# A pipeline of graph layers on one core: eight stages of a slot placed anew over its eight steps

## The chip, the cores and the metric

The kernel runs on one core of one Trainium2 chip. The metric is the device time of one execution in microseconds, of which the median over three runs is given. One further execution was recorded by the hardware profiler; every row below comes from it.

## The reference

The input x is 128 graphs of 64 nodes with 256 features; adj is the 0/1 matrix of each graph.

```python
h = jnp.maximum(_layernorm(x), 0.0)
x = x + L0(h, adj)                       # three layers of attention and FFN
h = jnp.maximum(_layernorm(x), 0.0)
x = x + L1(h, adj)                       # a linear map, and biases picked by labels
# L0, for each of three layers l:
    si = x @ attn_w[l, :d];  sj = x @ attn_w[l, d:]
    scores = si[:, :, None] + sj[:, None, :] + attn_b[l]
    scores = jnp.where(scores >= 0, scores, 0.2 * scores)
    attn = softmax(jnp.where(mask, scores, -jnp.inf))
    h = layernorm(x + attn @ x, g1[l], beta1[l])
    ff = gelu(h @ W1[l] + b1[l]) @ W2[l] + b2[l]      # 256 -> 1024 -> 256
    x = layernorm(h + ff, g2[l], beta2[l])
# L1:
    out = feature + einsum('bni,doi->bno', feature, weights)
    out = out + take(bias, graph).sum(axis=2)
```

## The kernel before, in words

The 8192 rows are cut into 16 groups of 512 rows (four tiles of 128 rows, two graphs in each). One group in one of the three layers is a unit, so there are 48 units. Four groups form a team; the units of a team go through layer 0, then 1, then 2, so that twelve slots make one turn, and four turns the whole. In a slot j each engine works on several units at once, each at another stage: `now` (unit j) is in its feed-forward part, `w` (j + 1) in its mixing and first layer norm, `s` (j + 2) in its attention scores, `v` (j - 1) in its second layer norm, `a2` and `a3` (j - 2, j - 3) in the last layer norm and the last map if they end a group, and `e` (j + 3) in the entry if it starts one.

A slot has eight steps, c = 0 to 7, one per chunk of 128 hidden columns. In each step PE makes the first product of chunk c (`first_product`, L905: six matmuls of 512 columns, since each float32 operand is split into a high and a low half in float16) and a second product of an earlier chunk (`second_product`, L913: twelve of 256 columns, three steps behind). ACT applies Gelu (L574) and writes the high half (L578); DVE writes the low half, act_lo (L856). A first product writes one of two PSUM banks and waits for the Gelu of the chunk two before it. All the other stages are hung into fixed steps by `if c == ...`, in the same way in the program of each engine. No scheduler orders anything: each engine runs its own list, and semaphores hold an instruction, with all behind it on its engine, until what it reads is written and what it overwrites is read.

The stages that the change touches, by their lines before:

- p is turned on PE (L955) out of `expd` into bank `ps_t`; ACT copies its high half (L588), DVE the low one, pt_lo (L735).
- The mixing (PE, L977) multiplies p with x_hi (ACT, L603) and x_lo (POOL, L496) into `ps_a`; DVE adds x and scales (u, L757), takes statistics (L702, L709 to L712), POOL makes the reciprocal root and a product (L456, L458, called u's scale), and ACT writes h over u in halves (L561, L607).
- h is turned (PE, L932) into `ps_s` and `ps_t`; ACT copies ht (L567) and DVE ht_lo (L813). The next unit's first product waits for both.
- hb is h times g1 plus a row, two passes of POOL (L500, L506); y (DVE, L769) adds it to the second product, its own statistics and scale follow, ACT writes xn (L621), and POOL's four passes L523 and L527 make the next layer's xs, or x2 in the last layer.
- Scores: eight dot products on DVE (L729, called dots), diag (POOL, L477), the spread matmul (PE, L987), score, leaky, max and shift on DVE (L777 to L786), the exponential on ACT (L616), its sum and reciprocal on DVE (L806, L808). ACT loads a table of functions ahead of the exponential and another ahead of the next Gelu.
- At a group's end: one-hot rows of the labels (DVE, L801), the counts (PE, L1024), last_n (ACT, L637) and its turn (PE, L932; L595 and L747 behind it), the last map (PE, L1001 and L1003) and the result (DVE, L830), which is stored.

All DMA issues are on SP. The weights are prepared in the prologue and the first turn (w_lo: L672, L678).

## Time and profile before

| | us |
|---|---|
| median of three runs | 1596.05 |
| lowest and highest | 1594.24, 1596.11 |
| the profiled execution's own time | 1595.42 |
| its span, first to last instruction | 1593.6 |
| mean granted clock of TensorE | 0.944 |

How it is read: a timeline row has the start in microseconds from the span's start, the duration, the engine, the line, the operation, what it writes and reads, and in brackets the idle time of its engine ahead of it with what ended it. The duration of merged rows (x2, x4) reaches from the first start to the last end. A window row adds up each engine's busy time in a stretch. "Issue" is idle time for which the profile shows no releaser.

### The profile page before, as it was taken

How to read it: one execution, taken by the hardware profiler on the slowest of the kernel's cores; microseconds unless marked ns; L12 is line 12 of the kernel's file. 1: busy time of each engine (PE TensorE's matmuls, PEld its weight loads, DVE VectorE, ACT ScalarE, POOL GpSimd, SP SyncE). 2: the span in 40 equal slices, each digit the busy share in tenths (PEclk: the TensorE clock that was granted, in tenths of full speed). 3: DMA queues.
4: the chain of work that ended last, by engine and by line, in shares of the span. 5: the costliest groups of instructions: out<-in, count | busy, mean ns of one | idle time of the engine just before them, and what ended most of it. 6: DMA issues, size and time to landing. Idle time of an engine off the chain costs nothing.

```text
span 1593.6 us, 27480 instructions
## 1 busy us (share of the span) xinstructions
PE 1357.1 (85%) x8960; PEld 924.5 (58%) x8960; DVE 1354.9 (85%) x3608; ACT 1072.2 (67%) x1725; POOL 853.0 (54%) x675
## 2 busy tenths in 40 slices
PE   4788878887889988888888989889798899898996
PEld 4556656554556656655555656556465566565664
DVE  6988787879999888789999888878999987887875
ACT  3667766776766766768666767758776667677662
POOL 3445544565644654656555546547655446456552
PEclk9899999999989999999999999989999999999998
DMA  7100100011100100001110010001101000000111
GB/s 238 44 1 1 40 1 1 19 37 51 37 21 15 44 1 2 1 21 31 37 39 21 26 32 1 1 1 37 49 26 34 14 15 1 1 1 4 31 41 60
DMA packets 42337, 42.87 MB, mean 27 GB/s; under 512 B 10801, under 2 KB 38481, under 8 KB 42193
## 3 DMA queue, kind: packets, MB, share of 16 engines
q1 hardware_dynamic: 42192, 41.09, 8.3%
q8 instruction: 74, 1.21, 0.3%
q14 instruction: 71, 0.57, 0.1%
HBM read 32.69 MB, written 8.39 MB: 26 GB/s over the span
## 4 chain that ended last, share of the span: by engine, by line
PE 40%; DVE 24%; ACT 17%; issue 16%; POOL 1%; DMA 1%; DVEq 0%; ACTq 0%; SPq 0%; POOLq 0%
PE ps_h L909 14%; PE ps_f L922 14%; DVE act_lo L856 5%; PE ps_a L977 5%; ACT y L621 4%; ACT act L574 3%; DVE stage L801 3%; DVE stats L702 3%; DVE ht L813 3%; ACT L574 3%; ACT L616 2%; DVE dots_junk L729 2%; ACT expd L616 1%; PE ps_a L1001 1%; DVE u L757 1%
## 5 line engine op out<-in xcount | busy, mean ns | idle before, releaser
L909 PE MATMUL ps_h<-ht,w_hi 128*128 128x512 f16 x1536 | 459.6, 381 | 20.4 <-DVE ht L813 13.6
L922 PE MATMUL ps_f<-w_hi,act_hi 128*128 128x256 f16 x1536 | 429.8, 280 | 7.6 <-DVE y L769 5.0
L922 PE MATMUL ps_f<-w_lo,act_hi 128*128 128x256 f16 x1536 | 428.2, 279 | 0.0
L922 PE MATMUL ps_f<-w_hi,act_lo 128*128 128x256 f16 x1536 | 427.4, 278 | 0.0
L574 ACT ACTIVATE act<-ps_h,b_f 128x512 f32<-128x512 f32 x384 | 261.6, 681 | 216.0 <-PE ps_h L909 209.4
L856 DVE SCALAR_TENSOR_TENSOR act_lo<-act,act_hi 128x512 f16<-128x512 f32 x384 | 380.8, 1005 | 10.7 <-ACT act_hi L578 6.1
L456 POOL TENSOR_TENSOR rstd<-var,half 128x4 f32<-128x4 f32 x128 | 153.1, 1196 | 375.8 <-DVE neg_mean L712 375.8
L909 PE MATMUL ps_h<-ht,w_lo 128*128 128x512 f16 x768 | 291.6, 380 | 0.0
L578 ACT ACTIVATE act_hi<-act 128x512 f16<-128x512 f32 x384 | 242.1, 630 | 27.7 <-ACT act L574 0.8
L909 PEld LDWEIGHTS ps_h<-ht,w_hi 128*128 128x128 f16 x1536 | 148.6, 98 | 129.6 <-issue 16.5
L977 PE MATMUL ps_a<-x_hi,pt 128*128 128x256 f16 x384 | 97.4, 337 | 119.8 <-issue 118.0
L922 PEld LDWEIGHTS ps_f<-w_hi,act_hi 128*128 128x128 f16 x1536 | 154.2, 100 | 58.2 <-issue 9.1
L922 PEld LDWEIGHTS ps_f<-w_lo,act_hi 128*128 128x128 f16 x1536 | 154.3, 100 | 41.8
L922 PEld LDWEIGHTS ps_f<-w_hi,act_lo 128*128 128x128 f16 x1536 | 153.8, 100 | 21.2
L500 POOL TENSOR_TENSOR hb<-u,g_r 128x1024 f32<-128x1024 f32 x48 | 113.1, 2357 | 84.1 <-ACT u L607 84.0
L603 ACT ACTIVATE x_hi<-xs 128x1024 f16<-128x1024 f32 x48 | 50.7, 1057 | 154.4 <-PE ps_a L977 154.4
L977 PEld LDWEIGHTS ps_a<-x_hi,pt 128*128 128x128 f16 x384 | 45.5, 119 | 147.9 <-issue 134.3
L477 POOL TENSOR_TENSOR diag<-delta,s_ij 128x256 f32<-128x256 f32 x48 | 29.5, 614 | 189.1 <-DVE s_ij L729 186.4
L909 PEld LDWEIGHTS ps_h<-ht,w_lo 128*128 128x128 f16 x768 | 75.3, 98 | 92.0 <-issue 2.4
L813 DVE SCALAR_TENSOR_TENSOR ht<-ps_s,ht 128x512 f16<-128x512 f32 x48 | 32.8, 683 | 110.1 <-ACT ht L567 110.1
L506 POOL TENSOR_TENSOR hb<-hb,c_r 128x1024 f32<-128x1024 f32 x48 | 117.6, 2449 | 0.2
L729 DVE CUSTOM_DVE_ANT_0 dots_junk<-xs,attn_r,attn_b_r 128x256 f32<-128x256 f32 x192 | 108.6, 566 | 2.4 <-issue 2.3
(112 smaller groups left out, 2539.6 us busy)
## 6 DMA issues: line engine op xcount, KB each, us to landing
x_in<-in_x SPq DMA_DIRECT2D x16, 512.0 KB, 4.9
stage<-in_x SPq DMA_DIRECT2D x16, 512.0 KB, 3.9
out<-stage SPq DMA_DIRECT2D x32, 256.0 KB, 2.2
stage<-in_w SPq DMA_DIRECT2D x6, 1024.0 KB, 9.0
adjt_in<-in_adj_t SPq DMA_DIRECT2D x32, 128.0 KB, 2.6
adj_in<-in_adj SPq DMA_DIRECT2D x16, 128.0 KB, 3.8
attn_r<-in_attn_w SPq DMA_DIRECT2D x1, 768.0 KB, 5.2
stage<-in_wl SPq DMA_DIRECT2D x1, 512.0 KB, 3.7
```

What stands on the lines that cost most here:

```text
L456: nc.gpsimd.tensor_tensor(rstd[:, ln, :], var[:, ln, :], half[:, :], ALU.pow).then_inc(done, 1)
L500: nc.gpsimd.tensor_tensor(hb[w.j % 2][:, :, :], h[:, :, :], rows_of(g1_r, w.p), ALU.mult).then_inc(hg_ready, 1)
L506: nc.gpsimd.tensor_tensor(hb[w.j % 2][:, :, :], hb[w.j % 2][:, :, :], rows_of(c1_r, w.p), ALU.add).then_inc(hb_ready, 1)
L574: nc.scalar.activation(act32[:, c % RING, :], ps_h[c % 2][:, :], ACT.Gelu, bias=b1_f[:, now.p, c:c + 1], scale=1.0 / (SA * SW)).then_inc(a ...
L578: nc.scalar.activation(act_hi[:, c % RING, :], act32[:, c % RING, :], ACT.Copy, scale=SA).then_inc(act_hi_ready, 1)
L621: nc.scalar.activation(xn[:, r, :], y[:, r, :], ACT.Identity, bias=shift[:, LN_Y, r:r + 1], scale=rstd[:, LN_Y, r:r + 1]).then_inc(xn_read ...
L729: nc.vector.tensor_tensor_reduce(dots_junk[:, i, :], xs[s.j % 3][:, r, :], attn_r[:, s.p, i, :], 1.0 / SA, attn_b_r[:, s.p:s.p + 1] if i = ...
L813: nc.vector.scalar_tensor_tensor(out=ht[w.j % 2][:, 1, k, :], in0=ps_k[k][:, :], scalar=SA, in1=ht[w.j % 2][:, 0, k, :], op0=ALU.mult, op1 ...
L856: nc.vector.scalar_tensor_tensor(out=act_lo[:, chunk % RING, :], in0=act32[:, chunk % RING, :], scalar=SA, in1=act_hi[:, chunk % RING, :], ...
L909: mm = nc.tensor.matmul(ps_h[c % 2][:, :], a[:, v.p, k, c * P:(c + 1) * P], ht[v.j % 2][:, b, k, :], start=(k == 0 and n == 0), stop=(k == ...
L922: mm = nc.tensor.matmul(ps_f[r // 2][:, r % 2, :], a[:, c % RING, r * P:(r + 1) * P], b[:, v.p, c, :], start=(c == 0 and r % 2 == 0 and n ...
L977: mm = nc.tensor.matmul(ps_a[r // 2][:, r % 2, :], pt[:, a, r, :], b[:, r, :], start=(n == 0), stop=(n == 2))
```

## The change

No computation is added or removed. Stages go to other steps of the slot, in the programs of all engines:

- p is turned in step 7 of the slot before, behind the second product; its copies are the first thing of step 0 on ACT and the last of step 0 on DVE. The mixing stands at the end of step 1.
- The spread and the scores go one step later (PE 3, DVE 4); the exponential is in step 5 of ACT behind xn, which is now split over steps 4 and 5; the sum is in step 7 of DVE. x_hi goes to step 2 of ACT, and h is written in one piece in step 3.
- ht_lo stands first in step 6 of DVE. The second products of PE now stand between the first product and most of the other stages.
- POOL does x_lo ahead of u's scale, and both passes over hb last.
- The counts go to step 0 of PE; last_n is turned in two parts, in steps 1 and 3, both through `ps_t`; the last map goes to steps 5 and 6, the result to steps 6 and 7.

```diff
@@ POOL
                 if a2.ends():
                     pool.wait_ge(last_var, g * 2 + 2)
+                    wait(pool, last_norm, g * R)
                     scale_and_shift(LN_LAST, last_rstd, g * 2 + 1)
-                if w.there():
-                    pool.wait_ge(u_var, w.done(2, 2))
-                    scale_and_shift(LN_U, u_rstd, w.done(2, 1))
                 if s.there():
                     pool.wait_ge(x_hi_ready, s.done(1, 1))
                     wait(pool, mixed, s.done(2))
                     nc.gpsimd.tensor_tensor(x_lo[:, :, :], xs[s.j % 3][:, :, :], x_hi[:, :, :], ALU.subtract).then_inc(x_lo_ready, 1)
+                if w.there():
+                    pool.wait_ge(u_var, w.done(2, 2))
+                    scale_and_shift(LN_U, u_rstd, w.done(2, 1))
...
+                if w.there():
+                    pool.wait_ge(h_ready, w.done(R, R))
+                    wait(pool, y_ready, upto(v, 2))
+                    nc.gpsimd.tensor_tensor(hb[w.j % 2][:, :, :], h[:, :, :], rows_of(g1_r, w.p), ALU.mult).then_inc(hg_ready, 1)
@@ ACT
-                    if c == 1 and s.there():
+                    if c == 2 and s.there():
...
                         nc.scalar.activation(x_hi[:, :, :], xs[s.j % 3][:, :, :], ACT.Copy).then_inc(x_hi_ready, 1)
-                    if c == 4 and s.there():
+                    if c in (4, 5) and v.there():
+                        act.wait_ge(y_rstd, v.done(2, 2))
+                        for r in HALVES[c - 4]:
+                            nc.scalar.activation(xn[:, r, :], y[:, r, :], ACT.Identity, bias=shift[:, LN_Y, r:r + 1],
+                                                 scale=rstd[:, LN_Y, r:r + 1]).then_inc(xn_ready, 1)
-                    if c == 4 and s.there():
+                    if c == 5 and s.there():
                         act.wait_ge(shift_ready, s.done(1, 1))
@@ DVE
+                    if c == 0 and w.there():
+                        dve.wait_ge(pt_hi_ready, w.done(1, 1))
+                        nc.vector.tensor_tensor(pt[:, 1, :, :].rearrange("p r i -> p (r i)"), ps_t[:, :],
+                                                pt[:, 0, :, :].rearrange("p r i -> p (r i)"), ALU.subtract).then_inc(pt_lo_ready, 1)
-                    if c == 3 and s.there():
+                    if c == 4 and s.there():
                         dve.wait_ge(spread, s.done(1, 1))
-                    if c == 6 and s.there():
+                    if c == 7 and s.there():
                         dve.wait_ge(exp_ready, s.done(2, 2))
-                    if c in (5, 6) and a3.ends():
+                    if c in (6, 7) and a3.ends():
@@ PE
+                    if c == 0 and a3.ends():
+                        pe.wait_ge(onehot_ready, g * 2 + 2)
+                        wait(pe, result_ready, g * 2 - 1)
+                        for l in range(LABELS // 2):
+                            mm = nc.tensor.matmul(ps_counts, pick[:, l, :], onehot[:, l, :],
+                                                  start=(l == 0), stop=(l == LABELS // 2 - 1))
...
+                    if c in (1, 3) and a3.ends():
...
+                        turn(last_n, k, ps_t, r_turned)
+                    if c == 3 and s.there():
+                        nc.tensor.matmul(ps_s[:, 0:R * N], blocks[:, :], diag[:, :, :].rearrange("p r n -> p (r n)"),
+                                         start=True, stop=True).then_inc(spread, 1)
+                    if c < FFN_LAG and v.there():
+                        second_product(v, c + C - FFN_LAG)
+                    if c >= FFN_LAG and now.there():
+                        second_product(now, c - FFN_LAG)
                     if c == 1 and w.there():
                         pe.wait_ge(pt_hi_ready, w.done(1, 1))
...
+                    if c == 5 and w.there():
+                        for k in range(K):
+                            turn(h, k, ps_k[k], h_turned)
-                        for r in HALVES[c - 3]:
+                        for r in HALVES[c - 5]:
+                    if c == 7 and s.there():
+                        pe.wait_ge(exp_ready, s.done(2, 2))
+                        wait(pe, ht_lo_ready, upto(w, K))
+                        for r in range(R):
+                            mm = nc.tensor.transpose(ps_t[:, r * P:(r + 1) * P], expd[:, r, :], ident[:, :])
```

The order of POOL in one ordinary slot of the last turn, before (diag to the last pass over xs; `u` is h there, `y` is xn):

```order
L477 TENSOR_TENSOR diag<-delta,s_ij 128x256
L456 TENSOR_TENSOR rstd<-var,half 128x4
L458 TENSOR_TENSOR shift<-neg_mean,rstd 128x4
L496 TENSOR_TENSOR x_lo<-xs,x_hi 128x1024
L500 TENSOR_TENSOR hb<-u,g_r 128x1024
L456 TENSOR_TENSOR rstd<-var,half 128x4
L458 TENSOR_TENSOR shift<-neg_mean,rstd 128x4
L506 TENSOR_TENSOR hb<-hb,c_r 128x1024
L523 TENSOR_TENSOR xs<-y,g_r 128x512
L527 TENSOR_TENSOR xs<-xs,beta_r 128x512
L523 TENSOR_TENSOR xs<-y,g_r 128x512
L527 TENSOR_TENSOR xs<-xs,beta_r 128x512
```

and in the changed kernel:

```order
L477 TENSOR_TENSOR diag<-delta,s_ij 128x256
L493 TENSOR_TENSOR x_lo<-xs,x_hi 128x1024
L456 TENSOR_TENSOR rstd<-var,half 128x4
L458 TENSOR_TENSOR shift<-neg_mean,rstd 128x4
L456 TENSOR_TENSOR rstd<-var,half 128x4
L458 TENSOR_TENSOR shift<-neg_mean,rstd 128x4
L517 TENSOR_TENSOR xs<-y,g_r 128x512
L521 TENSOR_TENSOR xs<-xs,beta_r 128x512
L517 TENSOR_TENSOR xs<-y,g_r 128x512
L521 TENSOR_TENSOR xs<-xs,beta_r 128x512
L525 TENSOR_TENSOR hb<-u,g_r 128x1024
L528 TENSOR_TENSOR hb<-hb,c_r 128x1024
```

x_lo has gone ahead of the first root (u's scale); the second root (y's) follows it directly; the two hb passes have gone from among these to the end, behind the xs passes.

The order of ACT from h's first half to the table load ahead of the Gelu of step 5, before (`u` is h):

```order
L561 ACTIVATE u<-u,shift,rstd 128x256 x2
L574 ACTIVATE act<-ps_h,b_f 128x512
L578 ACTIVATE act_hi<-act 128x512
L607 ACTIVATE u<-u,shift,rstd 128x256 x2
L574 ACTIVATE act<-ps_h,b_f 128x512
L578 ACTIVATE act_hi<-act 128x512
L616 ACT_TABLE_LOAD
L616 ACTIVATE expd<-shifted,ln_sp 64x4x64 x2
L574 ACT_TABLE_LOAD
```

and in the changed kernel from h to the Gelu of step 6 (`y` is xn):

```order
L603 ACTIVATE u<-u,shift,rstd 128x256 x4
L575 ACTIVATE act<-ps_h,b_f 128x512
L579 ACTIVATE act_hi<-act 128x512
L609 ACTIVATE y<-y,shift,rstd 128x256 x2
L575 ACTIVATE act<-ps_h,b_f 128x512
L579 ACTIVATE act_hi<-act 128x512
L609 ACTIVATE y<-y,shift,rstd 128x256 x2
L618 ACT_TABLE_LOAD
L618 ACTIVATE expd<-shifted,ln_sp 64x4x64 x2
L568 ACTIVATE ht<-ps_s 128x512
L568 ACTIVATE ht<-ps_t 128x512
L575 ACT_TABLE_LOAD
L575 ACTIVATE act<-ps_h,b_f 128x512
```

The exponential with its table load has gone from step 4 to the end of step 5, behind both halves of xn; ht's copies stand between it and the second table load, which is now ahead of the Gelu of step 6.

The order of DVE at the start of a slot, before, from the act_lo of chunk 7 (it stands between the two halves of the dots) to u:

```order
L856 SCALAR_TENSOR_TENSOR act_lo<-act,act_hi 128x512
L729 ISA dots_junk,s_ij<-xs,attn_r,attn_b_r 128x256
L729 ISA s_ij 128x1
L729 ISA dots_junk,s_ij<-xs,attn_r 128x256
L729 ISA s_ij 128x1
L729 ISA dots_junk,s_ij<-xs,attn_r,attn_b_r 128x256
L729 ISA s_ij 128x1
L729 ISA dots_junk,s_ij<-xs,attn_r 128x256
L729 ISA s_ij 128x1
L735 TENSOR_TENSOR pt<-ps_t,pt 128x512
L856 SCALAR_TENSOR_TENSOR act_lo<-act,act_hi 128x512
L757 SCALAR_TENSOR_TENSOR u<-ps_a,inv_sum,xs 128x256 x4
```

and in the changed kernel, from the act_lo of chunk 6 to the first dot of the second half:

```order
L847 SCALAR_TENSOR_TENSOR act_lo<-act,act_hi 128x512
L725 ISA dots_junk,s_ij<-xs,attn_r,attn_b_r 128x256
L725 ISA s_ij 128x1
L725 ISA dots_junk,s_ij<-xs,attn_r 128x256
L725 ISA s_ij 128x1
L725 ISA dots_junk,s_ij<-xs,attn_r,attn_b_r 128x256
L725 ISA s_ij 128x1
L725 ISA dots_junk,s_ij<-xs,attn_r 128x256
L725 ISA s_ij 128x1
L847 SCALAR_TENSOR_TENSOR act_lo<-act,act_hi 128x512
L853 TENSOR_TENSOR pt<-ps_t,pt 128x512
L725 ISA dots_junk,s_ij<-xs,attn_r,attn_b_r 128x256
```

pt's low half stands behind the first half of the dots and one act_lo, where it stood behind both halves.

## Rows read from the trace of the kernel before

**Rows 1.** The page: busy time and share of the span; groups of instructions.
```profile
PE 1357.1 (85%) x8960; PEld 924.5 (58%) x8960; DVE 1354.9 (85%) x3608; ACT 1072.2 (67%) x1725; POOL 853.0 (54%) x675
...
L574 ACT ACTIVATE act<-ps_h,b_f 128x512 f32<-128x512 f32 x384 | 261.6, 681 | 216.0 <-PE ps_h L909 209.4
L856 DVE SCALAR_TENSOR_TENSOR act_lo<-act,act_hi 128x512 f16<-128x512 f32 x384 | 380.8, 1005 | 10.7 <-ACT act_hi L578 6.1
...
L578 ACT ACTIVATE act_hi<-act 128x512 f16<-128x512 f32 x384 | 242.1, 630 | 27.7 <-ACT act L574 0.8
```

**Rows 2.** Windows by slots: length, busy us (instructions) by engine, clock, DMA.
```profile
core 0: us, PE busy (x) PEld busy (x) DVE busy (x) ACT busy (x) POOL busy (x), PEclk, DMA share, GB/s
533.21:559.94 26.73, 24.28 (x172) 16.80 (x170) 22.76 (x63) 19.12 (x31) 14.31 (x12) 1.00 0.20 55
589.26:617.26 28.00, 24.29 (x171) 16.82 (x171) 24.04 (x63) 20.26 (x33) 15.50 (x13) 1.00 0.01 1
533.21:735.86 202.65, 177.13 (x1193) 121.37 (x1190) 167.21 (x457) 142.74 (x227) 112.48 (x87) 0.96 0.05 15
1297.90:1497.40 199.50, 177.27 (x1193) 121.79 (x1191) 163.83 (x435) 140.80 (x223) 112.63 (x85) 0.96 0.02 6
106.80:356.40 249.60, 209.03 (x1361) 142.54 (x1362) 200.97 (x530) 171.12 (x270) 132.31 (x101) 0.92 0.05 16
735.86:775.96 40.10, 29.00 (x178) 18.26 (x179) 39.58 (x98) 25.55 (x43) 24.79 (x21) 0.91 0.17 50
```

**Rows 3.** The list of waits: total us, times, longest.
```profile
PE ps_a L977 <- issue: 118.0, 34, 7.1
```

**Rows 4.** Timeline of PE: start, us, line, tiles, [idle before <-releaser].
```profile
589.26 0.60 PE L909 MATMUL ps_h<-ht,w_hi 128*128 128x512 f16 x2 [0.57 <-DVE ht L813]
...
590.56 0.60 PE L955 MATMUL ps_t<-ident,expd 128*128 128x128 f32 x4
...
592.31 0.59 PE L909 MATMUL ps_h<-ht,w_hi 128*128 128x512 f16 x2
...
596.71 0.27 PE L977 MATMUL ps_a<-x_hi,pt 128*128 128x256 f16 x1 [2.94 <-issue]
...
617.26 0.60 PE L909 MATMUL ps_h<-ht,w_hi 128*128 128x512 f16 x2 [0.77 <-DVE ht L813]
...
770.22 3.61 PE L1024 MATMUL ps_a<-stage,pick 128*48 128x512 f16 x8 [5.80 <-DVE stage L801]
```

**Rows 5.** Timeline of DVE, first turn and the same slot.
```profile
170.31 2.29 DVE L678 SCALAR_TENSOR_TENSOR w_lo<-stage,w_hi 128x1024 f16<-128x1024 f32 x1
...
588.93 3.45 DVE L856 SCALAR_TENSOR_TENSOR act_lo<-act,act_hi 128x512 f16<-128x512 f32 x2
...
595.92 0.68 DVE L735 TENSOR_TENSOR pt<-ps_t,pt 128x512 f16<-128x512 f32 x1
...
600.69 0.69 DVE L856 SCALAR_TENSOR_TENSOR act_lo<-act,act_hi 128x512 f16<-128x512 f32 x1
```

**Rows 6.** Timeline of POOL, the same slot.
```profile
590.24 1.60 POOL L527 TENSOR_TENSOR xs<-xs,beta_r 128x512 f32<-128x512 f32 x1
...
602.03 1.02 POOL L456 TENSOR_TENSOR rstd<-var,half 128x4 f32<-128x4 f32 x1 [5.33 <-DVE neg_mean L712]
...
603.28 2.13 POOL L496 TENSOR_TENSOR x_lo<-xs,x_hi 128x1024 f16<-128x1024 f32 x1
606.83 2.36 POOL L500 TENSOR_TENSOR hb<-u,g_r 128x1024 f32<-128x1024 f32 x1 [1.42 <-ACT u L607]
```

**Rows 7.** Timeline of ACT, the same slot.
```profile
598.21 1.06 ACT L603 ACTIVATE x_hi<-xs 128x1024 f16<-128x1024 f32 x1 [2.98 <-PE ps_a L977]
...
603.36 1.09 ACT L561 ACTIVATE u<-u,shift,rstd 128x256 f32<-128x256 f32 x2 [1.12 <-POOL shift L458]
...
608.08 1.28 ACT L616 ACT_TABLE_LOAD   x1
...
613.06 2.06 ACT L621 ACTIVATE y<-y,shift,rstd 128x256 f32<-128x256 f32 x4
...
615.51 0.58 ACT L567 ACTIVATE ht<-ps_t 128x512 f16<-128x512 f32 x1
```

143 lines of the change are left out of this document (53 added, 90 removed).

## The prediction

> **What bounds the kernel now.** I read the page first, then the slots one by one (a slot reaches from one unit's first FFN matmul to the next unit's), then the list of waits, then one slot on four engines. The page shows no engine full: PE and DVE at 85%, ACT at 67%, POOL at 54% [rows 1]. So the bound must differ by place, and the slots say how [rows 2]. Seven ordinary slots (j = 3 to 9) of the second turn take 202.65 us, 28.95 each (the third turn's are alike), the same seven of the last turn 199.50, 28.5 each; in the one at 589.26, with the clock at 1.00, PE is busy for 24.29 of 28.00 us. Eight slots of the first turn take 249.60, 31.2 each. Where a group of rows ends as well (j = 10, 11, 0, 1) a slot is of another kind: 40.10 us with DVE busy for 39.58. There DVE sets the pace; in the ordinary ones PE waits for something. The list of waits says where: 118.0 us in 34 waits ahead of the mixing matmuls [rows 3].
>
> One ordinary slot, counted from its first matmul at 589.26 [rows 4]: first product, turn of p, second product, first product again, and at 4.5 PE stands still for 2.94 us; the mixing starts at 7.45 and the next slot at 28.0, 20.55 behind it. What ends the pause is DVE [rows 5]: two act_lo took 3.45 us together, where one alone shows 0.69; behind them come eight dots and another act_lo, and only then pt_lo, at 6.66 to 7.35. POOL is adding to xs during those act_lo, until 591.84 [rows 6]. Behind the mixing ACT is nearly without a gap from h at 14.1 to ht at 26.3 [rows 7], with the ht_lo pair of DVE and the next first product right behind. So an ordinary slot is **M + 20.55**, M being the start of the mixing; to be shorter it needs an earlier M or a shorter path behind it. The clock comes on top: the slots at 533.21 and 589.26 ran at 1.00, the seven together at 0.96 [rows 2]. At 28.0 for a full clock, the 0.95 us that are left of 28.95 are what those slots pay in which it fell to its lower level after the pause.
>
> **The change, part by part.** All durations are of this one trace. A first product is 1.30; a second one streams as many columns and is taken the same; with the turn of p it is 1.75, so that turn is 0.45 [rows 4]. Gelu 0.68 and act_hi 0.63 are 1.35 as a pair with the handoff [rows 1]. On DVE eight dots and an act_lo are 3.6 from start to start, 1.5 for four dots and 0.6 for act_lo or pt_lo [rows 5].
>
> *Mixing and p.* The turn of p leaves step 0 for the end of the step 7 before it, and the mixing goes behind the second product of step 1. PE can start the mixing at 4 x 1.3 = 5.2, where before it stood ready at 4.5; nothing is lost by that as long as pt_lo comes later. On DVE pt_lo stands behind four dots instead of eight: 1.5 off M.
>
> *The seam.* The two passes over hb, 2.36 us each [rows 6], go from the middle of the slot to behind the xs passes, so that they fall where one slot meets the next. There DVE wants act_lo and dots, and an act_lo that meets a POOL pass waits for its end [rows 5, 6]. I walk it, with S the start of h: xn's halves end at S+4.6 and S+7.0, POOL's four xs passes of 1.3 at S+9.8, the first hb pass at S+12.2; act_lo 5 waits for that and ends at S+12.9; the second hb pass holds until S+15.3, with row_sum and its reciprocal (0.9) beside it; act_lo 6 ends at S+15.9, four dots at S+17.4, act_lo 7 and pt_lo at S+18.7. If DVE is not let in between the two hb passes, act_lo 5 ends at 15.4, row_sum and act_lo 6 follow by 16.9, and M and T are 0.7 later. If POOL held DVE nowhere, M would be the 5.2 of PE.
>
> A rule stands against this move: the Trainium skill, SBUF — State Buffer, section "SBUF: two separate sides", says that a DVE instruction with two SBUF inputs and a GpSimd one exclude each other for the whole instruction. The long act_lo of this trace agree with it. By the rule alone the sum would be the one with the waits; without it the one at 5.2.
>
> *x_lo ahead of u's scale.* x_hi goes from step 1 to step 2, and POOL does x_lo (2.13) ahead of the root for u (1.02) [rows 6]. Before, that root began 5.3 behind the mixing and h 6.65 behind it [rows 4, 6, 7]. Now the first product of step 2 ends at M+2.6, its Gelu pair at M+4.05, x_hi (1.06) at M+5.1, x_lo at M+7.3, the root and its small product at M+8.6: S = **M+8.7**, a loss of 2.05.
>
> *ACT behind S.* Before, h, two pairs, table load, exp, table load, a pair, xn and ht, 13.9 to the next slot. Now the pair of step 3 lies ahead of h, and in a row stand: h 2.17, pair 1.35, half of xn 1.03, pair 1.35, half of xn 1.03, table load 1.28, exp 1.05, ht 1.05, table load 1.28, Gelu 0.68 [rows 1, 7] (exp is what is left between the table load at 608.08 and xn at 613.06 once a second load and a pair are off). That is 12.3. The next first product waits for this last Gelu, whose bank it needs; ht_lo ends at S+11.0. With a handoff **T = S+12.4 = M+21.1**.
>
> *The loop closes.* M = S+18.8-T = **6.4**, against 7.45, and T is 27.5 to 27.6, against 28.0 at the same clock. PE's idle time splits in three pieces (1.2 ahead of the mixing, 1.5 and 1.0 at the end) where it was one of 2.94 and a small one, so I take the clock's 0.95 as gained too; no row shows just these pauses, and the end of this guess on the other side is that the 0.95 stays. In the first turn a pass for w_lo, 2.29 on DVE [rows 5], lies at the seam once a slot: 29.2.
>
> *Ordinary slots.* 14 from 28.95 to 27.6: 19; 7 from 28.5: 6; in the first turn 249.6 to 8 x 29.2 and 2 for its slot j = 9, 235.6: 14. Together **-39 us**.
>
> *Slots where a group ends.* The counts leave step 7, where PE stood for 5.80 us for the one-hot rows and then took 3.61 for eight matmuls [rows 4], for step 0, behind a first product. DVE was busy for 39.58 of 40.10 us there and keeps its work [rows 2], so by its row there is 0.5 to gain, and by PE's 5.80, once a turn. Against it: in j = 11 and 0 POOL's x passes wait for the result of the group before, whose halves DVE now makes in steps 6 and 7, and behind them now come 4.7 us of hb, and only then the next slot's input scale, which holds ACT in step 1, and diag, which holds the spread: up to 10 us a turn (both hb passes in two slots). Between ends of -6 and +10 I take **-3** a turn, -9 for three, since PE is certain to get ahead of the one-hot rows and the loss needs DVE to be faster than POOL there. At the end of the program the two turns of last_n go one after the other through ps_t, with a copy and a subtraction between: 0.6 + 0.7 and 0.9 of matmuls, **+3**, bounds 0 and 7.
>
> Sum: -39 - 9 + 3 = -45 off the profiled execution's own 1595.4 (span 1593.6): 1550.4. The median of the runs stands 0.6 above that execution: **1551 us**.
>
> **Rivals.** *A, slower: the gain at M fails, the loss behind it stays.* If the dots too meet POOL passes at the seam, M stays at 7.45, and with x_lo ahead of u's scale and a table load ahead of the last Gelu the slot is 7.45 + 21.1 = 28.55; with a pause as long as now the clock's 0.95 stays, 29.5. That is +12 and +7 for the 14 and the 7 slots (0.55 and 1.0 each, rounded down) and little for the first turn; the end-of-group slots pay both hb passes in two slots a turn, up to +28. With +3 at the end: 1615 to 1645, 1620 as the middle of the likelier part. It decides from M = 6.9 on with the clock as it is, from 7.85 with a full clock. For it: act_lo has 380.8 us in 384, where 0.69 each would be 265 [rows 1, 5], so DVE meets POOL often already. Against: four dots in front of pt_lo are certain to go, and POOL makes no more passes than before.
>
> *B, much faster: DVE is not held at the seam.* The slot at 533.21 took 26.73 [rows 2] although nothing in it was made shorter. With M = 5.2, T is 26.3: 29 slots by 1.3 are 38 less than my sum, 1513. Against it: by the walk POOL's passes end later than now.
>
> *C, no change.* The lower clock stays although the pauses are shorter (+27), and the end-of-group slots lose instead of gain (+18): 1596. Within 0.2%, 3 us, is about what a measurement of this kernel can tell from no change.
>
> That the change does not do what it says is no rival: the orders ahead show each move.
>
> **The numbers.** My forecast, with 1520 to 1590 as its own range, 0.52; B 0.18; C 0.08; A 0.22. The range 1512 to 1606 takes in B and reaches into A. Faster 0.52 + 0.18 = 0.70, within 0.2% 0.08, slower 0.22.
>
> **What would show it.** Right: the wait ahead of the mixing falls from 118 us to some 40; in an ordinary slot at a full clock the mixing starts 6.4 in; a new idle piece of PE ahead of the first product is ended by ACT's Gelu; on POOL u's root starts right behind x_lo; ordinary slots take 27 to 28 us with a clock of 1.00; the wait for the one-hot rows is gone, with DVE still over 90% busy in j = 10. Wrong: ordinary slots above 28.5 with the mixing behind 7 us (A), PE waiting for POOL's diag or DVE for hb in j = 0 and 1 (A's second half), or slots near 26 us (B).

## The result, and the profile after

The change made the kernel **slower**: a median of 1636.51 us (1634.24 to 1637.13) against 1595.99 for the kernel before on the same chip, a ratio of 1.0254 [1.0236, 1.0272]. The forecast was 1551, the range 1512 to 1606: wrong in sign, and outside.

Cut at the first matmul of each first product, the two profiled executions compare as follows (us; "group end" means the five slots j = 10, 11, 0, 1, 2 that one turn spends with ending and entering groups; lines after are those of the changed kernel).

| stretch | before | after | difference | forecast |
|---|---|---|---|---|
| up to slot 2 | 106.8 | 102.8 | -4.0 | 0 |
| first turn, eight slots | 249.6 | 245.3 | -4.3 | -14 |
| seven ordinary slots, turns 2, 3, 4 | 202.6, 202.6, 199.5 | 199.1, 199.6, 198.6 | -7.4 | -25 |
| group end, three times | 176.8, 179.7, 179.7 | 190.6, 192.6, 190.0 | +37.0 | -9 |
| last slot but one | 28.7 | 27.3 | -1.4 | 0 |
| last slot and end of program | 67.5 | 86.6 | +19.1 | +3 |
| span | 1593.6 | 1632.4 | +38.8 | -45 |

So the ordinary slots did get shorter, by a third of what was forecast, and more than that was lost where groups end. The windows of the same cut, of the changed kernel (length, busy us of each engine with instructions, granted clock, DMA share, GB/s); the first row is the first turn, the next three are ordinary slots, then a slot j = 10, the four slots behind it, and the end:

```profile
102.79:348.07 245.28, 207.80 (x1360) 138.72 (x1361) 194.56 (x530) 171.53 (x270) 132.31 (x101) 0.94 0.06 17
538.65:737.78 199.13, 175.41 (x1192) 119.26 (x1189) 165.39 (x454) 143.19 (x225) 112.83 (x86) 0.97 0.05 16
564.81:594.08 29.27, 25.97 (x171) 17.48 (x171) 23.16 (x64) 20.47 (x32) 16.13 (x13) 0.94 0.00 1
594.08:621.71 27.63, 24.40 (x171) 16.71 (x171) 23.94 (x63) 20.44 (x32) 15.62 (x12) 1.00 0.00 1
737.78:772.41 34.63, 26.96 (x171) 17.66 (x171) 29.05 (x81) 24.17 (x40) 21.71 (x19) 0.90 0.17 51
772.41:930.41 158.00, 131.90 (x856) 85.54 (x857) 139.59 (x352) 100.60 (x163) 75.69 (x61) 0.95 0.07 22
1545.84:1632.44 86.60, 61.95 (x358) 36.52 (x355) 46.42 (x112) 28.48 (x50) 27.48 (x23) 0.84 0.13 43
```

The ordinary slot at a full clock takes 27.63, as forecast; its neighbour falls to 0.94 and takes 29.27. In j = 10 DVE is busy for 29.05 of 34.63 (84%, where the forecast wanted over 90%), before for 39.58 of 40.10 [rows 2].

The list of waits of the changed kernel (total us, times, longest):

```profile
DVE ht L786 <- ACT ht L568: 207.8, 49, 5.9
...
PE ps_f L918 <- DVE y L754: 103.6, 41, 5.1
ACT u L603 <- POOL shift L458: 101.2, 48, 4.2
POOL x L517 <- DVE stage L821: 97.6, 8, 14.2
...
PE ps_t L927 <- DVE pt L853: 41.2, 12, 7.4
PE ps_a L992 <- issue: 39.3, 32, 4.8
```

The wait ahead of the mixing fell from 118.0 [rows 3] to 39.3, as forecast, and a new one of 103.6 us stands in its place: PE waits for y. In the kernel before that wait had 5.0 us in 4 times, DVE's wait for ht 110.1, ACT's for u's scale 26.7, POOL's for the result (the store's tile `stage`, L830, here L821) 33.0.

One ordinary slot from its first matmul at 594.08, PE:

```profile
594.08 0.61 PE L905 MATMUL ps_h<-ht,w_hi 128*128 128x512 f16 x2
...
599.67 0.27 PE L992 MATMUL ps_a<-x_hi,pt 128*128 128x256 f16 x1 [0.21 <-issue]
...
608.13 0.28 PE L918 MATMUL ps_f<-w_hi,act_hi 128*128 128x256 f16 x1 [2.66 <-DVE y L754]
```

DVE in the same slot:

```profile
598.89 0.68 DVE L853 TENSOR_TENSOR pt<-ps_t,pt 128x512 f16<-128x512 f32 x1
...
605.73 1.68 DVE L707 TENSOR_SCALAR var<-mv 128x4 f32<-128x4 f32 x1
607.33 0.16 DVE L708 TENSOR_SCALAR neg_mean<-mv 128x4 f32<-128x4 f32 x1
607.40 1.27 DVE L754 SCALAR_TENSOR_TENSOR y<-ps_f,hb 128x512 f32<-128x512 f32 x2
...
619.20 0.69 DVE L786 SCALAR_TENSOR_TENSOR ht<-ps_s,ht 128x512 f16<-128x512 f32 x1 [3.34 <-ACT ht L568]
```

POOL, and then ACT, in the same slot:

```profile
605.01 2.37 POOL L493 TENSOR_TENSOR x_lo<-xs,x_hi 128x1024 f16<-128x1024 f32 x1 [2.87 <-ACT x_hi L598]
607.56 1.02 POOL L456 TENSOR_TENSOR rstd<-var,half 128x4 f32<-128x4 f32 x1 [0.18 <-DVE neg_mean L708]
```

```profile
608.89 2.07 ACT L603 ACTIVATE u<-u,shift,rstd 128x256 f32<-128x256 f32 x4 [2.39 <-POOL shift L458]
...
617.50 1.04 ACT L618 ACTIVATE expd<-shifted,ln_sp 64x256 f32<-64x256 f32 x2
618.57 0.60 ACT L568 ACTIVATE ht<-ps_s 128x512 f16<-128x512 f32 x1
```

The mixing starts 5.6 into the slot (6.4 forecast), h 9.2 behind it (8.7 forecast), the next slot 22.0 behind it (21.1 forecast). What the forecast did not have is the row at 608.13. The second product of step 3 is the first of a new unit and overwrites the banks `ps_f`, from which y is still to be read. y stands on DVE behind u, its statistics and `var`, and a `var` of four elements a row takes 1.68 us, since POOL's x_lo runs from 605.01 to 607.38. The same move of x_lo so delays two things: u's root starts behind it, and DVE, with y behind it, is held too.

It is at this pause that the clock falls. Of the seven slots from 538.65 on three ran at 0.94 (j = 4, 6, 8), and in each the granted clock went to 0.50, the lower of its two levels, just before the end of PE's wait for y: at 578.98, 637.01 and 695.03, where PE went on at 579.15, 637.37 and 695.23.

### The profile page after: what moved, and what is told of

The parts are those of the page before. It is cut to its first block, busy times and chain, and to the rows that moved or that the text cites. A ratio compares the mean times of both kernels' runs of the same rounds, so it can differ in the third digit from the quotient of the medians.

```text
span 1632.4 us, 27483 instructions
## 1 busy us (share of the span) xinstructions
PE 1366.0 (84%) x8960; PEld 914.0 (56%) x8960; DVE 1337.6 (82%) x3608; ACT 1081.7 (66%) x1725; POOL 853.1 (52%) x675
## 4 chain that ended last, share of the span: by engine, by line
DVE 34%; PE 25%; issue 18%; ACT 18%; POOL 3%; DMA 1%; DVEq 0%; ACTq 0%; SPq 0%; POOLq 0%
PE ps_f L918 10%; PE ps_h L905 10%; DVE act_lo L847 8%; DVE stats L698 6%; ACT y L609 4%; DVE u L742 4%; DVE dots_junk L725 4%; ACT L618 3%; ACT act L575 3%; DVE stage L799 2%; ACT ht L568 2%; PE ps_a L992 2%; DVE y L754 2%; DVE ht L786 2%; POOL rstd L456 2%
## 5 line engine op out<-in xcount | busy, mean ns | idle before, releaser
L918 PE MATMUL ps_f<-w_hi,act_hi 128*128 128x256 f16 x1536 | 430.9, 281 | 103.9 <-DVE y L754 103.6
L905 PE MATMUL ps_h<-ht,w_hi 128*128 128x512 f16 x1536 | 473.6, 391 | 13.1 <-ACT act L575 9.8
L847 DVE SCALAR_TENSOR_TENSOR act_lo<-act,act_hi 128x512 f16<-128x512 f32 x384 | 372.3, 975 | 10.0 <-ACT act_hi L579 5.4
L905 PE MATMUL ps_h<-ht,w_lo 128*128 128x512 f16 x768 | 298.3, 388 | 0.0
L456 POOL TENSOR_TENSOR rstd<-var,half 128x4 f32<-128x4 f32 x128 | 136.2, 1064 | 198.7 <-DVE neg_mean L708 198.5
L493 POOL TENSOR_TENSOR x_lo<-xs,x_hi 128x1024 f16<-128x1024 f32 x48 | 110.7, 2306 | 120.1 <-ACT x_hi L598 120.0
L603 ACT ACTIVATE u<-u,shift,rstd 128x256 f32<-128x256 f32 x192 | 99.6, 589 | 101.2 <-POOL shift L458 101.2
L477 POOL TENSOR_TENSOR diag<-delta,s_ij 128x256 f32<-128x256 f32 x48 | 42.5, 886 | 220.4 <-DVE s_ij L725 217.2
L905 PEld LDWEIGHTS ps_h<-ht,w_lo 128*128 128x128 f16 x768 | 76.9, 100 | 96.5 <-issue 10.2
L528 POOL TENSOR_TENSOR hb<-hb,c_r 128x1024 f32<-128x1024 f32 x48 | 125.2, 2609 | 3.8
L517 POOL TENSOR_TENSOR xs<-y,g_r 128x512 f32<-128x512 f32 x64 | 86.4, 1350 | 66.8 <-ACT y L609 66.8
L609 ACT ACTIVATE y<-y,shift,rstd 128x256 f32<-128x256 f32 x192 | 103.7, 588 | 14.9 <-POOL shift L458 14.9
```

Of the source, the lines that this page charges most:

```text
L456: nc.gpsimd.tensor_tensor(rstd[:, ln, :], var[:, ln, :], half[:, :], ALU.pow).then_inc(done, 1)
L493: nc.gpsimd.tensor_tensor(x_lo[:, :, :], xs[s.j % 3][:, :, :], x_hi[:, :, :], ALU.subtract).then_inc(x_lo_ready, 1)
L528: nc.gpsimd.tensor_tensor(hb[w.j % 2][:, :, :], hb[w.j % 2][:, :, :], rows_of(c1_r, w.p), ALU.add).then_inc(hb_ready, 1)
L603: nc.scalar.activation(h[:, r, :], u[:, r, :], ACT.Identity, bias=shift[:, LN_U, r:r + 1], scale=rstd[:, LN_U, r:r + 1]).then_inc(h_ready, 1)
L609: nc.scalar.activation(xn[:, r, :], y[:, r, :], ACT.Identity, bias=shift[:, LN_Y, r:r + 1], scale=rstd[:, LN_Y, r:r + 1]).then_inc(xn_read ...
L847: nc.vector.scalar_tensor_tensor(out=act_lo[:, chunk % RING, :], in0=act32[:, chunk % RING, :], scalar=SA, in1=act_hi[:, chunk % RING, :], ...
```

## The experiments

Theory 1, after the result: at group ends DVE stands still for ht with the one-hot rows queued behind it. Theory 2: x_lo ahead of u's scale is what lengthens the slot. Theory 3: y comes too late for PE's banks. Theory 4: POOL's passes over hb, now last, hold the entry and the scores at group ends. Rivals stand in each expectation. Line numbers are those of the run named; the times are medians, the ratios against the kernel before. Where the three group ends are added up, they take 536.2 us in the kernel before and 573.2 in the changed one.

**e1, one-hot rows ahead of ht_lo.** In step 6 of DVE the loop with `ht_lo` (L784 to L788) is moved behind the one-hot rows:

```diff
-                    if c == 6 and w.there():
...
                     if c in (5, 6) and a2.ends():
...
                         one.then_inc(onehot_ready, 1)
+                    if c == 6 and w.there():
+
+                        for k in range(K):
+                            dve.wait_ge(ht_hi_ready, w.done(K, k + 1))
...
```

> The changed kernel, with DVE's second half of the one-hot rows ahead of ht_lo in step 6, as it was before. Theory 1 (the loss of 10 to 14 us a turn in the end-of-group slots is that DVE, the pacing engine there, now stands 3.2 to 5.1 us a slot for ht with the one-hot rows queued behind that wait): three to four such waits a turn go down by about 2.3 us each, the time falls by 15 to 30 us, to 1607 to 1622. Theory 2 (the loss is POOL, which waits 13.5 and 14.2 us for the result of the group before and then has x, hb, the input scale and diag to do in a row): the time stays within 5 us of 1636.

1619.11, 1.0151 [1.0133, 1.0170]: 17 us less than the changed kernel: the three group ends take 561.4, about 4 less each, and the end of the program 9 less. Theory 1 holds, for a part.

**e2, hb as before.** POOL's two passes over hb go back to either side of y's root:

```diff
                     scale_and_shift(LN_U, u_rstd, w.done(2, 1))
+                if w.there():
+                    pool.wait_ge(h_ready, w.done(R, R))
+                    wait(pool, y_ready, upto(v, 2))
+                    nc.gpsimd.tensor_tensor(hb[w.j % 2][:, :, :], h[:, :, :], rows_of(g1_r, w.p), ALU.mult).then_inc(hg_ready, 1)
                 if v.there():
...
                     scale_and_shift(LN_Y, y_rstd, v.done(2, 1))
+                if w.there():
+                    pool.wait_ge(hg_ready, w.done(1, 1))
+                    nc.gpsimd.tensor_tensor(hb[w.j % 2][:, :, :], hb[w.j % 2][:, :, :], rows_of(c1_r, w.p), ALU.add).then_inc(hb_ready, 1)
```

> The changed kernel, with POOL's two hb passes back where they were (the multiply ahead of y's root, the add behind it, both ahead of the xs passes). Theory 2: hb is made during the 13 to 14 us in which POOL waited for the result, so j = 0 and 1 are some 4.7 us shorter each and the end of the program 5 us: 1636 - 3 x 9.4 - 5 = 1603. Theory 1: at most 5 us are gained in these slots. In the ordinary slots y's root comes behind the hb multiply again, and as the chain of the changed kernel runs through y's root, each may be up to 2 us longer there: +0 to +50.

1664.65, 1.0431 [1.0407, 1.0455]: 28 us more. The group ends gained 1 to 4 each and the end 7.6, but seven ordinary slots took 212.7 instead of 199.1. In them xn starts 6.1 us behind h instead of 3.9, since y's root now stands behind an hb pass, and the turn of p waits 3.3 us a slot for ht. Theory 4 had a right place, this cure for it is wrong, and the loss is more than the expectation allowed (1653 at most).

**e3, u's scale first.** On POOL:

```diff
+                if w.there():
+
+                    pool.wait_ge(u_var, w.done(2, 2))
+                    scale_and_shift(LN_U, u_rstd, w.done(2, 1))
                 if s.there():
...
                     nc.gpsimd.tensor_tensor(x_lo[:, :, :], xs[s.j % 3][:, :, :], x_hi[:, :, :], ALU.subtract).then_inc(x_lo_ready, 1)
-                if w.there():
-
-                    pool.wait_ge(u_var, w.done(2, 2))
-                    scale_and_shift(LN_U, u_rstd, w.done(2, 1))
```

> The changed kernel, with u's root and product ahead of x_lo on POOL, as before. My prediction's step (h starts at M+8.7 because x_lo of 2.13 us stands in front, and the slot is bound by ACT from h on): an ordinary slot is up to 2 us shorter, 29 slots, 1580 to 1600. Rival (the chain goes through y, whose root is what ACT waits for behind h): h starts 2 us earlier and the slot is the same, within 5 us of 1636.

1590.53, 0.9975 [0.9958, 0.9992]: 46 us less than the changed kernel, the largest gain of any single edit to it. The seven ordinary slots take 192.0, the first turn's eight 235.2, the three group ends 561.4, as in e1. Windows of e3, one ordinary slot and the seven, and the list of waits:

```profile
551.12:578.60 27.48, 24.60 (x171) 16.69 (x171) 23.77 (x63) 20.50 (x32) 15.95 (x13) 1.00 0.00 1
525.76:717.78 192.02, 171.97 (x1193) 116.77 (x1190) 168.13 (x454) 143.56 (x225) 112.86 (x87) 1.00 0.06 16
```

```profile
PE ps_f L918 <- DVE y L754: 49.0, 38, 4.8
```

At a full clock the slot is 27.48 where it was 27.63, so the path itself gained next to nothing, as the rival had it: h starts 0.9 us earlier in the slot (14.0 instead of 14.8, M + 7.7 instead of M + 9.2), but POOL's second hb pass ends 2.9 us into the slot instead of 2.2, the mixing starts at 6.3 instead of 5.6, and the next slot comes 13.5 behind h instead of 12.8. The 1580 to 1600 of the expectation came true for another reason than it gives. In e3's slot PE waits for y 1.19 us instead of 2.66, and all seven slots run at 1.00 instead of 0.97. In these slots the edit's gain of 7.1 us is thus for the most part the clock's: seven slots of 27.63 are 193.4, and the changed kernel took 199.1.

**e4, y early.** DVE makes y in step 2, ahead of u's last statistics:

```diff
-                    if tail_step:
+                    if c == 2 and v.there():
```

> The changed kernel, with DVE's y moved from step 3 to step 2, ahead of act_lo 1 and of the aggregate of u. Theory (the wait of 2.66 us ahead of the second product of step 3 in 41 slots is for y, which frees its bank, and y also starts the chain that ends in xn, exp and ht): the wait goes to under 1 us, xn's root comes 1.3 to 3 us earlier, and an ordinary slot gets 1 to 2 us shorter: 1636 - 29 to 58 = 1580 to 1607. Rival (ACT from h on sets the end): PE's wait only moves to ht and the time stays within 5 us of 1636.

1614.75, 1.0129 [1.0109, 1.0148]: 22 us less. The wait for y is nearly gone (10.2 us in 4 times), so theory 3 had the cause of that wait; but the p turn now waits 73.0 us for ht (35 times, 12.0 before this edit), since u's statistics have gone behind y. So half of the rival came true too, PE's pause moved, the clock of the ordinary slots stays at 0.96, and the time is outside the 1580 to 1607 that were expected:

```profile
PE ps_t L1029 <- DVE ht L786: 73.0, 35, 2.7
```

**e5, the three together**, e1 + e3 + e4.

> The changed kernel with the three edits together: one-hot rows ahead of ht_lo, u's scale ahead of x_lo, y in step 2. Theory A (three separate waits on three chains): the gains of 17, 46 and 22 us add, 1551. Theory B (u's scale and y lie on the same chain, the one that starts at the mixing and ends in ht): the edit on y adds little to the one on u's scale, 1570 to 1577. With y ahead of u's aggregate u's scale itself comes 1.3 us later, so it can even be worse than the other two alone (1573).

1630.94, 1.0226 [1.0202, 1.0250]. The edits do not add up: alone they gave 17, 46 and 22, together 5.6, less than either theory had. What stands in the way is in its list of waits:

```profile
PE ps_t L1029 <- DVE ht L798: 78.7, 34, 7.2
PE ps_a L992 <- issue: 35.9, 20, 5.1
```

**e9, without e4**, e1 + e3.

> The changed kernel with two edits: one-hot rows ahead of ht_lo, u's scale ahead of x_lo. Theory (two separate places: the one acts in the end-of-group slots and at the end, the other in the ordinary slots): gains of 17 and 46 us add, 1573; then it was the early y that spoiled the three together (1631). Rival (the one-hot rows ahead of ht_lo spoil it, because with a shorter slot DVE no longer has the time for them there): 1600 or more.

1582.15, 0.991 [0.9884, 0.9937], 49 us better than e5, and 9 short of what 17 and 46 would give. Its p turn waits 20.2 us for ht. Once u's scale is first on POOL, u's statistics are what the slot hangs on, and y ahead of them makes h late: in the same ordinary slot it starts 15.0 us in, in e9 14.0, and the slots are 28.5 and 27.45. That is 20 us in the 21 ordinary slots and 9 in the first turn; 22 more lie in the group ends (580.7 and 558.2), for which the same account was not shown. The one-hot rows add little once u's scale is first: the group ends are 558.2 here and 561.4 in e3.

**e6, the turns of last_n together**, on top of e5: both in step 1 through `ps_s` and `ps_t`, as before the change, the last map in steps 3 and 4, the result in 5 and 6:

```diff
-                        turn(last_n, k, ps_t, r_turned)
+                        for k in range(K):
+                            turn(last_n, k, ps_k[k], r_turned)
...
-                    if c in (6, 7) and a3.ends():
+                    if c in (5, 6) and a3.ends():
...
-                    if c in (5, 6) and a3.ends():
+                    if c in (3, 4) and a3.ends():
```

> The kernel with the three edits together, and the stages of a group's end back where they were in the slot: last_n turned in one go in step 1 through two banks, the last map in steps 3 and 4, the result in steps 5 and 6. Theory 2 (what is left of the loss in the end-of-group slots, 7 us a turn, and at the end of the program, 10 to 18 us, is the later result, for which POOL waits 13 to 14 us, and the turn in series): the time falls by 15 to 40 us against the run with the three edits. Rival (DVE's own work paces these slots): within 5 us, of which the program's end is some 5.

1631.52, 1.0227 [1.0199, 1.0256], as e5. It took 9 off the end of the program (78.1 to 68.9) and gave it back in the slots. The rival's "within 5 us" came true.

**e7, only pt_lo moved, in the kernel before.** Behind four dots instead of eight:

```diff
-                    if c == 1 and w.there():
...
                     last_step = c == 1 and a2.ends()
...
+                    if c == 0 and w.there():
+
+                        dve.wait_ge(pt_hi_ready, w.done(1, 1))
+                        nc.vector.tensor_tensor(pt[:, 1, :, :].rearrange("p r i -> p (r i)"), ps_t[:, :],
+                                                pt[:, 0, :, :].rearrange("p r i -> p (r i)"), ALU.subtract).then_inc(pt_lo_ready, 1)
                     if tail_step:
```

> The kernel BEFORE, with one edit: DVE makes pt_lo at the end of step 0, behind four dots, and no longer in step 1 behind eight. My prediction's model (ordinary slot = start of the mixing + 20.55, PE waiting for pt_lo alone): the mixing starts 1.5 us earlier, slots are 1.5 us shorter and the clock falls less: 1596 - 29 x 1.5 to 2.5 = 1525 to 1552. Rival (the chain behind the mixing gives it back: ACT is loaded from h to ht): less than half of it, above 1575.

1552.49, 0.9736 [0.9713, 0.9758]: this one move is worth 43 us, 29 in the 21 ordinary slots and 14 in the first turn, which is more than the 39 that the forecast took for all of them from the whole change. Windows of e7, two ordinary slots, the seven, and the five of a group end; behind them two rows of PE's timeline:

```profile
546.13:573.51 27.38, 24.45 (x170) 16.71 (x171) 23.73 (x63) 20.16 (x33) 16.37 (x13) 1.00 0.00 1
573.51:600.89 27.38, 24.44 (x170) 16.68 (x171) 23.74 (x63) 20.16 (x33) 16.39 (x13) 1.00 0.01 1
519.72:712.85 193.13, 172.55 (x1192) 117.94 (x1190) 167.17 (x457) 142.25 (x227) 115.89 (x87) 0.99 0.06 16
712.85:891.98 179.13, 155.06 (x1026) 103.71 (x1027) 167.53 (x429) 122.24 (x203) 98.00 (x80) 0.95 0.10 29
```

```profile
573.51 0.60 PE L909 MATMUL ps_h<-ht,w_hi 128*128 128x512 f16 x2 [0.69 <-DVE ht L808]
579.38 0.27 PE L977 MATMUL ps_a<-x_hi,pt 128*128 128x256 f16 x1 [1.36 <-issue]
```

The pause ahead of the mixing is 1.36 instead of 2.94 [rows 4], the mixing starts at 5.87 instead of 7.45, and the clock stays at 1.00 in these two slots and at 0.99 in the seven. The group ends keep their 179.

**e8, only the counts moved, in the kernel before**, from step 7 to step 0:

```diff
+                    if c == 0 and a3.ends():
+                        g = a3.group()
+                        pe.wait_ge(onehot_ready, g * 2 + 2)
...
-                    if c == 7 and a2.ends():
-                        g = a2.group()
...
```

> The kernel BEFORE, with one edit: the counts go from the end of step 7 to step 0 of the next slot, behind the first product. If PE's wait of 5.80 us there is on the path, j = 10 is 5 to 7 us shorter in three turns and the time falls by 15 to 21 us, to 1575 to 1581. If DVE paces the slot (busy 39.58 of 40.10), nothing comes of it: 1590 to 1597.

1589.78, 0.997 [0.9957, 0.9982]: 5 us faster, no more; the group ends stay at 177 to 180. Slot j = 10 falls from 40.1 to 37.4 and j = 11 rises from 33.0 to 36.5, so over both nothing is gained, as the second of the two expectations had it. Where the 5 us come from was not shown.

**e10, e7 + e8.**

> The kernel BEFORE with two edits: pt_lo behind four dots, counts in step 0. If the counts still gain what they gained alone (5 us): 1547. If they gained it only because DVE was late elsewhere: 1552 as with pt_lo alone, within 3 us.

1554.06, 0.9745 [0.9724, 0.9767], as e7: with pt_lo moved the counts give nothing.

**e11, the exponential behind ht**, on top of e9: ACT's `expd` (L618) goes from the end of step 5 to step 6, behind the copies of ht and ahead of the Gelu:

```diff
                             nc.scalar.activation(ht[w.j % 2][:, 0, k, :], ps_k[k][:, :], ACT.Copy, scale=SA).then_inc(ht_hi_ready, 1)
+                    if c == 6 and s.there():
...
                     if now.there():
...
-                    if c == 5 and s.there():
...
```

> The changed kernel with the two edits (one-hot rows ahead of ht_lo, u's scale first) and on ACT the exponential behind ht's copies, so that these no longer wait for a table load and the exponential (2.3 us). Theory (DVE stands 3.5 us in each end-of-group slot for ht, which ACT makes late; that idle time is what these slots lost): DVE's wait for ht falls by 2 us a slot, and the kernel is 10 to 30 us below the run without this edit. Rival (the sum of the exponentials, which DVE takes in step 7, then waits instead, and the turn of p with it): within 5 us.

1562.96, 0.979 [0.9764, 0.9816], 19 us better than e9. A table load and an exponential, 2.3 us, stood ahead of ht on ACT in the changed kernel (616.21 to 618.57). DVE's wait for ht fell from 207.8 us in the changed kernel and 132.2 in e9 to 40.3. So 92 us less of this wait gave 19 us of time, of which the profiled executions have 7 in the three group ends (551.3).

**e12, hb last, in the kernel before** with e7's edit: both passes behind the xs passes.

```diff
-                    pool.wait_ge(h_ready, w.done(R, R))
...
                     scale_and_shift(LN_Y, y_rstd, v.done(2, 1))
-                if w.there():
-                    pool.wait_ge(hg_ready, w.done(1, 1))
...
                         nc.gpsimd.tensor_tensor(to[:, half_rows, :], to[:, half_rows, :], rest[:, half_rows, :], ALU.add).then_inc(x_ready, 1)
+                if w.there():
+                    pool.wait_ge(h_ready, w.done(R, R))
...
+                if w.there():
+                    pool.wait_ge(hg_ready, w.done(1, 1))
...
```

> The kernel BEFORE with pt_lo behind four dots and POOL's two hb passes behind the xs passes, as the change has them. My prediction's walk of the seam: the second hb pass holds DVE's act_lo there for 2.4 us, so the mixing starts later than with pt_lo alone, but the roots for y come 2.4 us earlier. Net by the walk 0 to 1 us a slot slower: 1552 to 1580; and the x passes of j = 11 and 0, which wait 5.1 us for the result, have the hb passes behind them: up to 3 x 9.4 on top. If it is faster than 1552, the hb order was a good part of the change.

1701.44, 1.0663 [1.0635, 1.0692]: 149 us slower than e7, the largest loss, and far outside the expected 1552 to 1608. Of it 103 us lie in the 21 ordinary slots and 37 in the first turn. At the seam of two slots of e12, DVE, then POOL:

```profile
622.86 3.44 DVE L851 SCALAR_TENSOR_TENSOR act_lo<-act,act_hi 128x512 f16<-128x512 f32 x2
626.23 2.56 DVE L729 CUSTOM_DVE_ANT_0 dots_junk<-xs,attn_r,attn_b_r 128x256 f32<-128x256 f32 x1
...
628.72 2.55 DVE L729 CUSTOM_DVE_ANT_0 dots_junk<-xs,attn_r 128x256 f32<-128x256 f32 x1
...
631.20 0.48 DVE L729 CUSTOM_DVE_ANT_0 dots_junk<-xs,attn_r,attn_b_r 128x256 f32<-128x256 f32 x1
```

```profile
625.71 2.79 POOL L524 TENSOR_TENSOR hb<-u,g_r 128x1024 f32<-128x1024 f32 x1
628.58 2.40 POOL L527 TENSOR_TENSOR hb<-hb,c_r 128x1024 f32<-128x1024 f32 x1
```

Each of the two POOL passes holds one dot product until it ends (2.56 and 2.55, free of them 0.48), and pt_lo stands behind them: the mixing starts 10.2 into an ordinary slot instead of 5.9, PE's wait ahead of it is 197.3 us, and the clock of these slots is 0.90 to 0.92. That is what rival A feared of the seam. In the ordinary slots of the changed kernel it does not come to that: there the second pass ends at 596.3, only act_lo is held by it (2.04 at 594.83), and the dots begin at 596.79, free of POOL. At its group ends it does, as shown below.

**e13, e6's edit again, on top of e11.**

> The changed kernel with one-hot rows ahead of ht_lo, u's scale first and the exponential behind ht (1563), and the group-end stages back in steps 1, 3 to 4 and 5 to 6. With the early y this edit gave 9 us at the program's end and cost 5 in the end-of-group slots and 4 in the ordinary ones. Theory (the turn in series and the later result are what the end of the program lost, and only that): the last slot with the drain falls from 78.5 to some 69, the end-of-group slots stay within 2 us a turn, 1554. Rival (the earlier result frees POOL's x passes, and they were on the path): the end-of-group slots gain 3 to 5 us a turn as well, 1540 to 1547.

1553.83, 0.9743 [0.9723, 0.9763], 9 us better than e11: 10.5 at the end of the program, 0.5 to 3.3 at each group end, and 1.5 to 1.8 given back in each seven ordinary slots. The edit that did nothing on e5 works here.

**e14, both hb passes behind y's root and ahead of the x passes**, on top of e11:

```diff
                     scale_and_shift(LN_Y, y_rstd, v.done(2, 1))
+                if w.there():
+                    pool.wait_ge(h_ready, w.done(R, R))
...
+                if w.there():
+                    pool.wait_ge(hg_ready, w.done(1, 1))
...
                         nc.gpsimd.tensor_tensor(to[:, half_rows, :], to[:, half_rows, :], rest[:, half_rows, :], ALU.add).then_inc(x_ready, 1)
-                if w.there():
-                    pool.wait_ge(h_ready, w.done(R, R))
...
```

> The same kernel of 1563 us, with POOL's two hb passes behind y's root but ahead of the x and xs passes. POOL then makes hb while it waits for the result in j = 11 and 0, and y's root is not delayed. Theory (the run of x, hb, input scale and diag behind the late result is what is left of the loss in the end-of-group slots): 3 to 5 us a turn less there, and nothing in ordinary slots or up to 1 us a slot more, since the xs passes now stand at the seam: 1550 to 1575. Rival (at the seam the next slot's dots wait for xs, which is 4.7 us later): 1 to 3 us a slot more, 1590 and above.

1547.52, 0.9706 [0.9685, 0.9727], 15 us better than e11. Windows of e14, seven ordinary slots and the five of a group end:

```profile
513.21:705.05 191.84, 170.16 (x1192) 117.08 (x1190) 186.56 (x446) 144.53 (x228) 118.74 (x88) 1.00 0.05 15
705.05:883.78 178.73, 154.16 (x1029) 100.79 (x1026) 172.03 (x441) 122.97 (x200) 92.65 (x77) 0.97 0.10 31
```

The group end is back at 178.7 (184.2 in e11, 192.6 in the changed kernel), and the ordinary slots do not pay for it, though DVE is busy for 186.56 us in them, 18 more than in e3, held by the passes. The three group ends take 534.3, no more than in the kernel before. Theory 4 holds.

**e15, e13 + e14.**

> Both edits on the kernel of 1563 us: group-end stages as before and hb ahead of xs. If the two act on different waits, their effects against 1563 add, within 4 us; if both free POOL in the same slots, the sum is less than its parts.

1542.82, 0.9664 [0.9637, 0.9691]: the fastest version, 3.4% ahead of the kernel before, and ahead of e7 as well, as the two intervals do not meet. On top of e11 the two edits gave 9 and 15 us one by one and 20 together, 4.4 short of their sum, where the expectation allowed 4.

## Why the prediction was wrong, point by point

**The earlier mixing: right.** pt_lo behind four dots takes 1.5 us off M. In e7, where nothing else is changed, the mixing starts 1.58 earlier and the slot is 27.38 instead of 28.0. The pause ahead of the mixing fell to some 40 us in the whole of the changed kernel, as forecast.

**x_lo ahead of u's root: the delay was right, what it costs was not.** The forecast had a loss of 2.05 in S and let the next slot follow 12.4 behind S. Measured are h at M + 9.2 (M + 8.7 forecast) and a slot of 27.63 at a full clock (27.6 forecast). That this number agrees is partly luck: the mixing started 0.8 us earlier than forecast and the next slot 0.9 later behind it, and the two cancel. And S does not set the slot: in e3, where x_lo is no longer in front, h starts at M + 7.7 and the slot is still 27.48. What the move did cost was not in the forecast: DVE's `var` was held too, y behind it, and so PE.

**PE's pauses: the step that failed in the ordinary slots.** The forecast let PE's idle time split in three pieces and took the clock's 0.95 as gained. It missed that the second product of step 3 waits for y to be read out of `ps_f`: one piece of 2.66 us a slot, nearly the old 2.94 [rows 4]. So the clock did not come back in every slot: 27.63 at 1.00, 29.27 at 0.94, each fall at the end of this pause, and -12 in place of -39 for all of them. With the pieces as small as forecast, in e3 (0.87 and 1.19), the clock stays at 1.00, seven slots take 192.0, 27.4 each, and the first turn's eight take 235.2 (235.6 forecast for those eight). That 235.6 rests on 29.2 for a slot, for which the forecast gives no sum (27.6 and a pass of 2.29 would be 29.9). The forecast named the other end of its guess, that the clock's 0.95 stays; what it did not walk is each bank that PE overwrites.

**Group ends: wrong in sign, -9 forecast, +37 measured.** The gain was argued from PE's 5.80 us for the one-hot rows and from DVE being busy for 39.58 of 40.10 us in j = 10 [rows 2, 4]. Slot j = 10 is shorter, 34.6 instead of 40.1, but work went over its end with it: DVE has 81 instructions in it instead of 98, and 108 in j = 11 instead of 88, and the two slots together take 74.8 us, before 73.1. e8, with the counts moved alone, shows the same. The slots behind j = 10 paid: single slots j = 11, 0, 1, 2 took 33.0, 38.6, 38.8, 29.3 before and 40.2, 43.1, 41.2, 33.5 after. So moving the counts gained nothing over the two slots, and two mechanisms made the loss, both shown by experiments. The first is DVE standing still for ht, here in j = 10, and the one-hot rows behind it; in these five slots it is idle for 24.0 of 192.6 us, in the same five before for 12.4 of 179.7:

```profile
769.90 0.69 DVE L786 SCALAR_TENSOR_TENSOR ht<-ps_s,ht 128x512 f16<-128x512 f32 x1 [5.09 <-ACT ht L568]
770.50 0.68 DVE L786 SCALAR_TENSOR_TENSOR ht<-ps_t,ht 128x512 f16<-128x512 f32 x1
771.10 3.87 DVE L799 TENSOR_SCALAR stage<-adjt_h,labels 128x512 f16<-128x512 f16 x4
```

The forecast took a busy engine for one that stays busy. Its 39.58 us held because its work was there when it came to it; with ht late (behind u's scale, a table load and the exponential) and everything behind ht_lo in one list, it was not. e1, e3 and e11 take this apart: one group end goes 192.6, 188.1 (e1), 187.8 (e3), 187.5 (e9), 184.2 (e11), and the three together 573.2, 561.4, 561.4, 558.2, 551.3, so this is 22 of the 37 us, and 12 of it go with either of the first two edits. The second is POOL, here from the late result of j = 11 into j = 0:

```profile
811.19 1.26 POOL L517 TENSOR_TENSOR x<-y,g_r 128x512 f32<-128x512 f32 x1 [13.49 <-DVE stage L821]
812.53 1.66 POOL L521 TENSOR_TENSOR x<-x,stage 128x512 f32<-128x512 f32 x1
814.15 1.26 POOL L517 TENSOR_TENSOR x<-y,g_r 128x512 f32<-128x512 f32 x1
815.50 1.26 POOL L521 TENSOR_TENSOR x<-x,stage 128x512 f32<-128x512 f32 x1
816.72 2.34 POOL L525 TENSOR_TENSOR hb<-u,g_r 128x1024 f32<-128x1024 f32 x1
819.14 2.40 POOL L528 TENSOR_TENSOR hb<-hb,c_r 128x1024 f32<-128x1024 f32 x1
821.51 1.19 POOL L456 TENSOR_TENSOR rstd<-var,half 128x4 f32<-128x4 f32 x1
```

POOL stands 13.49 us for the result (5.1 before), and hb, which had been ready long before, goes behind it; the input scale follows only at 821.51, 8.9 us into the slot, and diag at 12.9 (9.3 before). The queue on POOL is half of it. The hb passes also hold the dots of DVE, one pass each, and with them pt_lo and PE, which turns last_n only when DVE has read pt_lo out of `ps_t`:

```profile
816.87 2.48 DVE L725 CUSTOM_DVE_ANT_0 dots_junk<-xs,attn_r,attn_b_r 128x256 f32<-128x256 f32 x1 [2.58 <-issue]
...
819.28 2.55 DVE L725 CUSTOM_DVE_ANT_0 dots_junk<-xs,attn_r 128x256 f32<-128x256 f32 x1
```

```profile
823.85 1.11 PE L927 MATMUL ps_t<-ident,stage 128*128 128x128 f32 x4 [5.25 <-DVE pt L853]
```

Free of POOL the two dots would be 0.47 and 0.41. In this slot, j = 0, pt_lo comes 10.5 us in (9.1 before), the turn of last_n at 11.3 (9.8 before, behind a pause as long), and the mixing at 14.7 (11.6 before); in e11 it starts at 10.8, and in e14, with hb made ahead of the x passes, at 7.8. So at the group ends rival A had both halves right: from j = 11 to 2 the mixing starts 2.4 to 5.7 us later in the slot than before, and the hb passes stand behind the late result. The forecast had priced the second at up to +28 and set it against a gain, instead of walking it on the lists of POOL and DVE as the seam was. e14, on top of e11, takes away the 15 us that were left of the group ends' loss.

**End of the program: +3 forecast, +19.1 measured.** The extra copy and subtraction between the turns were priced, not that the last map comes two steps later and the result one, and that POOL's x passes, and with them the last group's norm, wait for it there as well. e1 takes off 9, the early turn and result (e13) 10.5. The 4 us gained up to slot 2 were not forecast either: slot 2 begins at 102.8 in e4 too, at 103.6 in e3, but at 106.9 in e1, and the cause stays open.

**The rule on the shared port.** The forecast set the exclusion of the Trainium skill, SBUF — State Buffer, section "SBUF: two separate sides", against the move of hb. It is borne out: in e12 and at the changed kernel's group ends dots of 0.47 us take 2.5, and e12 loses 149 us, with the clock that falls in its longer pauses. The forecast's walk had only act_lo meet POOL, and neither the dots of a group end nor `var` in the middle of the slot.

Of the rivals none came as written. A had the right side, and the 1636.5 measured lie in its 1615 to 1645, but in the ordinary slots its first half (M stays) is false and the mixing's gain is real; its number fits partly by luck. Its sum has a slip too: 14 slots by 0.55 are 7.7, not 12. And the range that ends at 1606 does not reach into A, which begins at 1615.

## What to carry to other kernels

Moving stages on engines with fixed lists is a bundle of trades: e7's one move gave 2.7%, and the whole of the change took it away and 2.5% more. For each stage that is moved, list every buffer and bank that someone waits to have back from it (here `ps_f` from y, `ps_t` from pt_lo), and price what stands behind its wait on the same engine, above all in the rarest kind of slot, where inputs come late. Edits that gain alone need not add up (17, 46 and 22 us gave 5.6 together), so a set is to be timed as a set, and a failed edit tried again once the wait in front of it is gone (e6 and e13).

## What was not expected of the hardware

- A DVE instruction of four elements a row (`var`, L707) was held for 1.5 us by a POOL pass (1.68 at 605.73, 0.17 in e3). It reads one operand in SBUF. The Trainium skill, VectorE: DVE Perf Modes, section "Mode 2×_2P — use both read ports for one tensor", says that a float32 tensor_scalar can take both read ports; the row agrees with that, and smallness is no protection.
- The same for the one-hot rows: four of them took 3.87 us at 771.10 and 1.13 at 852.12.
- With the same pause of 2.66 us in both, TensorE's clock fell in the slot at 564.81 (0.94) and stayed at 1.00 in the one at 594.08. In e3 and e7, with pauses of 1.4 us and less in the slots shown, the seven ordinary slots together ran at 1.00 and 0.99. The length of one pause does not tell it all: in e7 the clock stayed at 1.00 in j = 6, with a pause of 2.40 ahead of the mixing, and fell in j = 8 behind one of 2.25. A slot that fell cost 1.6 us more (29.27 and 27.63).
